# Expert hidden units produced already transposed, in three mixture-of-experts layers of a fused model

## What was changed

The up weights become the stationary operand and `xT` the moving one, so that the product comes out as hidden units by tokens: `hT` is written directly by the activation, and the turn of `h`, its copy and a pipeline stage are gone. The stationary pieces are read from a fixed buffer, `up_w`. In the gated layers a transfer from DRAM fills it for each step (128 x 1024 floats, 512 KB, three buffers); in layer 3 ScalarE and VectorE each copy two 128x128 pieces per step out of the weights in SBUF (two buffers), each reading the step's entry into a register. TensorE reads one entry per step, for the down weights. `Fori` is gone: all steps are written out on all engines.

```diff
-def in_slots(nc, eng, T, slot, first=2):
-    for k in range(first + 4):
+def in_slots(T, slot):
+    for k in range(T + 2):
         slot(0, k)
-    with eng.Fori(4, T - 4, 4) as s:
-        s = nc.s_assert_within(s, 4, T - 8, ...)
-        for k in range(first, first + 4):
-            slot(s, k)
-    for k in range(first, 6):
-        slot(T - 4, k)
...
-        h = sb("h", [P, 2, HID], F32)
+        up_w = sb("up_w", [P, 3, 2 * HID], F32) if m.gated else sb("up_w", [P, 2, HID], F32)
...
+        def copy_up(eng, copy, k, first, done):
+            need(eng, up_done, k - 1)
+            at = entry(eng, k)
+            for j in (first, first + 1):
+                last = copy(up_w[:, k % 2, P * j:P * j + P], weights[:, ds(field(at, j), P)])
+            last.then_inc(done, 1)
...
 # SyncE
+                def load_up(k):
+                    need(sp, up_done, k - 2)
+                    sp.dma_start(up_w[:, k % 3, :], arg[f"f{layer}_w"][:, ds(entry(sp, k), 2 * HID)]).then_inc(up_w_in[k % 3], 16)
...
                 def slot(s, k):
                     if alive(s, k, 3):
                         load(s, k + 3)
+                    if m.gated and alive(s, k, 2):
+                        load_up(k + 2)
                     if alive(s, k, -2):
                         store(s, k - 2)
...
 # TensorE (narrow_slot, which interleaved turns and products, goes too)
-                def gated_slot(s, k):
-                    e = held_entry(s, k) if alive(s, k) else None
+                def slot(s, k):
                     if alive(s, k, 1):
                         can_turn_x(s, k + 1)
-                        turn_x(k + 1, 0).then_inc(turned_x, 1)
+                        for j in range(m.per_step):
+                            last = turn_x(k + 1, j)
+                        last.then_inc(turned_x, 1)
+                    before = entry(pe, k - 1) if alive(s, k, -1) else None
                     if alive(s, k):
-                        can_up(s, k)
-                        nc.tensor.matmul(c.bank[k % 2][:, :], xT[:, k % 2, :], weights[:, ds(e, HID)], start=True, stop=True).then_inc(silu_go, 1)
-                    before = held_entry(s, k - 2) if alive(s, k, -2) else None
-                    early(s, k)
-                    if alive(s, k):
-                        nc.tensor.matmul(c.bank[2 + k % 2][:, :], xT[:, k % 2, :], weights[:, ds(e + HID, HID)],
-                                         start=True, stop=True).then_inc(up_done, 1)
+                        can_up(k)
+                        if m.gated:
+                            for j in range(4):
+                                last = nc.tensor.matmul(c.bank[k % 2][:, P * j:P * j + P], up_w[:, k % 3, P * j:P * j + P], xT[:, k % 2, :], start=True, stop=True)
+                            last.then_inc(silu_go, 1)
+                            for j in range(4):
+                                last = nc.tensor.matmul(c.bank[2 + k % 2][:, P * j:P * j + P], up_w[:, k % 3, HID + P * j:HID + P * j + P], xT[:, k % 2, :],
+                                                        start=True, stop=True)
+                        else:
+                            for j in range(4):
+                                last = nc.tensor.matmul(c.bank[k % 2][:, P * j:P * j + P], up_w[:, k % 2, P * j:P * j + P], xT[:, k % 2, P * j:P * j + P],
+                                                        start=True, stop=True)
+                        last.then_inc(up_done, 1)
                     if alive(s, k, -1):
-                        can_turn_h(s, k - 1)
+                        can_down(k - 1)
                         for j in range(4):
-                            last = turn_h(k - 1, j)
-                        last.then_inc(turned_h, 1)
-                    if alive(s, k, -2):
-                        can_down(s, k - 2)
...
+                            h = hT[:, (k - 1) % 2, P * j:P * j + P]
+                            if m.gated:
+                                last = nc.tensor.matmul(y_bank[k % 2][:, 0:P], h, weights[:, ds(before + (2 * HID + P * j), P)], start=(j == 0), stop=(j == 3))
+                            else:
+                                last = nc.tensor.matmul(y_bank[k % 2][:, P * j:P * j + P], h, weights[:, ds(field(before, j) + P, P)], start=True, stop=True)
                         last.then_inc(down_done, 1)
...
 # ScalarE
+                    if not m.gated and alive(s, k, 1):
+                        copy_up(act, nc.scalar.copy, k + 1, 0, up_w_act)
...
-                        nc.scalar.activation(h[:, k % 2, :], c.bank[k % 2][:, :], ACT.Relu).then_inc(h_done, 1)
-                def keep_h(s, k):
-                    act.wait_ge(turned_h, s + (k + 1))
-                    need(act, down_done, s + (k - 1))
-                    nc.scalar.copy(hT[:, k % 2, :], h_bank[:, :]).then_inc(hT_ready, 1)
+                        nc.scalar.activation(hT[:, k % 2, :], c.bank[k % 2][:, :], ACT.Relu).then_inc(hT_ready, 1)
...
 # VectorE
-                    v.tensor_tensor(h[:, k % 2, :], silu[:, k % 2, :], c.bank[2 + k % 2][:, :], ALU.mult).then_inc(h_done, 1)
+                    v.tensor_tensor(hT[:, k % 2, :], silu[:, k % 2, :], c.bank[2 + k % 2][:, :], ALU.mult).then_inc(hT_ready, 1)
...
                     if alive(s, k, 1):
                         keep_x(s, k + 1)
+                        if not m.gated:
+                            copy_up(dve, v.tensor_copy, k + 1, 2, up_w_dve)
```

More of the change, by code:

```diff
@@ L1927, in __init__ @@
         assert self.steps % 4 == 0 and self.tiles * P <= TABLE and self.tiles <= P
-def in_slots(nc, eng, T, slot, first=2):
-    for k in range(first + 4):
+def in_slots(T, slot):
+    for k in range(T + 2):
         slot(0, k)
-    with eng.Fori(4, T - 4, 4) as s:
-        s = nc.s_assert_within(s, 4, T - 8, skip_runtime_bounds_check_because="the loop goes by fours")
-        for k in range(first, first + 4):
-            slot(s, k)
-    for k in range(first, 6):
-        slot(T - 4, k)
 def experts_phase(c, layer, arg, routes=None):
@@ L1999, in experts_phase @@
         x_in_pool = [sem(f"x_in_pool{k}") for k in range(4)]
-        turned_x, xT_ready, up_done, silu_done, h_done = (sem(n) for n in ("turned_x", "xT_ready", "up_done", "silu_done", "h_done"))
-        turned_h, hT_ready, down_done, y_ready = (sem(n) for n in ("turned_h", "hT_ready", "down_done", "y_ready"))
+        up_w_in = [sem(f"up_w_in{k}") for k in range(3)]
+        up_w_act, up_w_dve = sem("up_w_act"), sem("up_w_dve")
+        turned_x, xT_ready, up_done, silu_done = (sem(n) for n in ("turned_x", "xT_ready", "up_done", "silu_done"))
+        hT_ready, down_done, y_ready = (sem(n) for n in ("hT_ready", "down_done", "y_ready"))
         stored = [sem(f"stored{k}") for k in range(4)]
         back_used = sem("back_used")
-        x_bank, h_bank, y_bank = c.bank[4], c.bank[6], (c.bank[5], c.bank[7])
+        x_bank, y_bank = c.bank[4], (c.bank[5], c.bank[7])
         def rows_of(table, s):
@@ L2019, in rows_at, with entry, field @@
             return c.rows3[ds(at, P), :]
+        def entry(eng, k):
+            at = eng.value_load(owner[0:1, k:k + 1])
+            if not m.gated:
+                return at
+            return nc.s_assert_within(at, 0, m.last * m.cols, skip_runtime_bounds_check_because="entries are clipped to the last expert")
+        def field(v, j):
+            shift = 6 * j - 8
+            e = ((v >> shift) if shift > 0 else (v << -shift)) & (63 * m.cols)
+            return nc.s_assert_within(e, 0, m.last * m.cols, skip_runtime_bounds_check_because="entries are clipped to the last expert")
         def alive(s, k, d=0):
@@ L2215, in slot @@
                         load(s, k + 3)
+                    if m.gated and alive(s, k, 2):
+                        load_up(k + 2)
                     if alive(s, k, -2):
                         store(s, k - 2)
+                if m.gated:
+                    load_up(0)
+                    load_up(1)
                 sp.wait_ge(c.scattered, 16 * (m.before + NT * K))
@@ L2221, in _ @@
                     load(0, k)
-                in_slots(nc, sp, T, slot, first=1)
+                in_slots(T, slot)
             @block.gpsimd
@@ L2238, in _ @@
                         load(0, k)
-                    in_slots(nc, pool, T, slot, first=1)
+                    in_slots(T, slot)
                     pool.wait_ge(routes.packing, 16)
@@ L2245, in _ @@
             def _(pe):
[L2246 to L2272, removed]
                 def can_turn_x(s, k):
@@ L2278, in can_turn_x, with can_up @@
                     need(pe, xT_ready, s + k)
[L2280 to L2290, removed]
+                def can_up(k):
+                    pe.wait_ge(xT_ready, k + 1)
+                    need(pe, hT_ready, k - 1)
+                    if m.gated:
+                        pe.wait_ge(up_w_in[k % 3], 16 * (k // 3 + 1))
+                    else:
+                        pe.wait_ge(up_w_act, k + 1)
+                        pe.wait_ge(up_w_dve, k + 1)
```

(84 more changed lines are left out.)

## The computation

```python
# layer 1 (top 1 of 8, 7 of them used) and layer 2 (top 2 of 8), hidden width 512
hid = jax.nn.silu(x @ w_gate[e]) * (x @ w_up[e])
y = hid @ w_down[e]
# layer 3 (top 4 of 64), hidden width 128
h = jnp.einsum('nd,kde->nke', xf, keys)
scores = jax.nn.relu(h) * gates[:, :, None]
out = jnp.einsum('nke,kev->nv', scores, values)
```

## Where the time went without the edit

| | before |
|---|---|
| median of 3 runs | 1439.2 us (1430.29 to 1440.43) |
| span of the profiled execution | 1440.3 us |
| TensorE busy (products) | 996.1 us, 69% |
| TensorE busy (weight loads) | 574.5 us, 40% |
| VectorE, ScalarE, GpSimd busy | 687.0, 505.3, 482.5 us |
| mean granted TensorE clock | 0.774 |
| DMA, mean over the span | 128 GB/s |

### Its profile

How to read it: one execution, slowest core, us unless ns; L and a number is a source line. 1 busy time by engine, 2 the same in 40 slices (tenths; PEclk the granted TensorE clock), 3 DMA queues, 4 the chain that set the end, 5 groups by cost and what they waited for, 6 DMA issues and landing times. The chain is left out here.

```text
span 1440.3 us, 22375 instructions
## 1 busy us (share of the span) xinstructions
PE 996.1 (69%) x6407; PEld 574.5 (40%) x6408; DVE 687.0 (48%) x2298; ACT 505.3 (35%) x1002; POOL 482.5 (34%) x756
## 2 busy tenths in 40 slices
PE   4699998769983699747888830999607851999300
PEld 1133333426563366522333320566405530777200
DVE  6588888262335133355556440333334982633222
ACT  2388787522211133124454410333205540323100
POOL 2422430034500400425454317000161575322475
PEclk7599999869955899955555655899857975899755
DMA  5254643299999211123443201111111111444212
GB/s 197 68 172 148 200 154 121 74 419 417 422 381 410 87 38 40 37 86 120 139 138 118 76 8 51 37 42 42 37 48 49 59 50 57 123 137 137 72 52 68
DMA packets 113711, 184.74 MB, mean 128 GB/s; under 512 B 13690, under 2 KB 86156, under 8 KB 103764
## 3 DMA queue, kind: packets, MB, share of 16 engines
q1 hardware_dynamic: 102340, 163.15, 32.4%
q0 software_dynamic: 9216, 18.89, 4.5%
q10 hardware_dynamic: 2064, 1.57, 0.3%
HBM read 66.78 MB, written 116.39 MB: 127 GB/s over the span
## 5 line engine op out<-in xcount | busy, mean ns | idle before, releaser
L665 DVE TENSOR_REDUCE a_neg_max<-bank 128x1 f32<-128x512 f32 x256 | 163.2, 684 | 46.9 <-PE bank L860 44.8
L725 ACT ACTIVATE wb<-bank 128x512 f32<-128x512 f32 x256 | 145.3, 599 | 49.5 <-PE bank L882 49.1
L2040 POOL DMA_INDIRECT e_back<-rows_out,e_pos x48 | 45.5, 948 | 240.8 <-DMA rows_out<-e_y 137.3
L2293 PE MATMUL bank<-ident,e_xs 128*128 128x128 f32 x192 | 56.0, 295 | 90.2 <-DMA e_xs<-rows_in 52.1
L660 DVE CUSTOM_DVE_ANT_0 bank<-bank,a_tri 128x128 f32<-128x128 f32 (+1 forms) x256 | 84.4, 388 | 61.3 <-PE bank L855 61.0
L882 PE MATMUL bank<-a_QS,a_KS 51*128 51x256 bf16 x512 | 93.8, 280 | 17.1 <-DMA a_QS<-a_m_rows 9.8
L860 PE MATMUL bank<-a_KS,a_QS 48*128 48x512 bf16 x256 | 98.9, 419 | 7.4 <-DMA a_QS<-a_q_dram 6.6
L2399 DVE COPY e_xT<-bank 128x128 f32<-128x128 f32 (+1 forms) x96 | 40.3, 419 | 112.2 <-PE bank L2293 110.5
L2031 POOL DMA_INDIRECT rows_in<-xn,e_pos x48 | 46.6, 970 | 134.8 <-SPq L1116 86.6
L2405 DVE TENSOR_TENSOR e_h<-e_silu,bank 128x512 f32<-128x512 f32 x64 | 44.1, 688 | 89.9 <-PE bank L2310 45.3
L900 PE MATMUL bank<-wb,a_V 128*9 128x256 f32 x1024 | 80.2, 387 | 7.4 <-ACT wb L725 5.8
(11 more groups left out here) (345 smaller groups left out, 2249.6 us busy)
## 6 DMA issues: line engine op xcount, KB each, us to landing
rows<-wb SPq DMA_DIRECT2D x17, 4096.0 KB, 29.9
rows_in<-wa SPq DMA_DIRECT2D x8, 1024.0 KB, 9.5
wa<-in_f_w SPq DMA_DIRECT2D x8, 1024.0 KB, 7.0
rows_out<-e_y SPq DMA_DIRECT2D x32, 256.0 KB, 2.4
a_KS<-a_k_dram SPq DMA_DIRECT2D x32, 192.0 KB
wa<-in_f_w SPq DMA_DIRECT2D x8, 768.0 KB, 7.2
wb<-in_f_w SPq DMA_DIRECT2D x8, 768.0 KB, 24.7
a_QS<-a_q_dram SPq DMA_DIRECT2D x56, 96.0 KB
```

The costliest lines, as they stand in the source:

```text
L665: nc.vector.tensor_reduce(least, a_bank[(2 * n + t) % 3][:, :], AX.X, ALU.max, negate=True).then_inc(max_done, 1)
L725: nc.scalar.activation(E[:, h % EBUFS, 512 * u:512 * u + 512], b_bank[u][:, :], ACT.Exp).then_inc(exp_done, 1)
L2040: pool.indirect_dma_start(out=back[:, n % BACK, :], out_offset=None, in_=rows_out[:, :], in_offset=bass.IndirectOffsetOnAxis(ap=pos[:, n:n ...
L2293: return nc.tensor.transpose(x_bank[:, P * j:P * j + P], xs[:, k % 4, P * j:P * j + P], c.ident[:, :])
```

## On the chip

Faster: a run takes 2.7% less time than it did.

The changed kernel takes 1399.51 us (median of 4 runs, 1389.89 to 1400.64), the kernel before 1434.74 us in the same comparison (1428.91 to 1440.43): ratio 0.9728, 95% interval 0.9691 to 0.9764. The profiled execution has a span of 1398.7 us, against 1440.3 us.

A forecast was written before the change was run, and what follows sets the result against it. TensorE was taken to bound the gated steps, and issue of entry reads to slow layer 3. From 1439 us, 19 us (64 gated steps) and 21 us (layer 3) came off: 1399 us, range 1370 to 1430.

The forecast's parts named there:

- Gated steps, arithmetic: Layers 1 and 2: TensorE needs 0.11 + 1.78 + 0.89 = 2.78 us a step, 0.38 us less.
- Gated steps, price of the transfers: Layers 1 and 2: 512 KB per step lands in 5 to 6 us, only just hidden by three buffers; 2.85 us per step.
- Layer 3, removal of the turns' TensorE time: Layer 3 steps: taking out four turns of h removes 0.44 us of TensorE time.
- Layer 3, reads behind queued products: Layer 3: 0.9 us a step is issue, entries read between short instructions; one entry read behind queued products, without the loop, helps.
- Layer 3, what holds it back: Layer 3: TensorE could reach 2.2 us, but VectorE's copies and register read and the loads of x hold it to 2.9.
- Layer 3, size: Layer 3: 32 steps, each 0.67 us shorter (3.57 to 2.9 us), give 21 us.
- The sum: Whole kernel: 1439 - 19 - 21 = 1399 us, with both gains reaching the end because the stages lie end to end.
- The rival, transfers landing after 10 us and layer 3 with half its gain: Gated steps take 4 us (54 us lost), layer 3 gains only 10 us: 1483 us; slower by over 1% given 0.10.

## Afterwards

### Why the prediction was right, and where its reasons were not

The direction was right. That the time was right to the microsecond (1399 said, 1399.5 measured) is luck: three terms were off and their errors cancelled, and the kernel before, taken as 1439 us, had a median of 1434.7 us in the comparison, so that 40 us were forecast and 35 us (by the medians) or 39 us (by the ratio) were won.

The main cause has two halves. In the gated layers 1 and 2, TensorE's time sets the step, and the four turns of h (128x128 pieces turned on TensorE) that are gone are the gain: from 3.16 to 2.79 us between one step's first up product and the next, and with four idle turns put back in the changed kernel the step is 3.23 us and the kernel takes 27 us more. In layer 3, where the larger gain lies, the turns are worth next to nothing (2.88 us a step with four idle turns put back, 2.86 us without). There a step fell from 3.57 to 2.86 us. Writing the steps out, with one entry read per step on TensorE, gave 0.44 us of it in the kernel before (3.13 us). The other 0.27 us come from SyncE's order, in which a store of y now hardly waits (7.4 us over the stage) and so no longer holds back the loads of x: with the turns still there and only that store put one step later, the written-out kernel went from 3.11 to 2.85 us a step.

- Gated steps, arithmetic: right. I summed 2.78 us from the turn of x, eight short up products at the pitch of the down products, and the down products; 2.79 us was measured. Splitting a long product into four short ones cost nothing to speak of, 1.79 against 1.72 us.
- Gated steps, price of the transfers: mis-sized in two ways. I expected 5 to 6 us to land, barely hidden, and added 0.07 us a step. They landed in 3.9 us in the median, and without them the steps are as long (2.72 and 2.74 us against 2.71 and 2.74 us). What I left out is the start: the first two transfers of 512 KB are issued ahead of the first x, which in layer 1 then reaches TensorE 4.5 us after its issue instead of 1.9 us, and each gated layer starts about 4.7 us later. So 19 us were forecast, 22.3 us were won from the first x to the last y and 9.5 us given back; with the change in the gated layers alone the kernel is 10 us faster (7 to 14).
- Layer 3, removal of the turns' TensorE time: the step of the prediction that failed. I counted 0.44 us for four turns among the gains. Four idle turns put back into the changed kernel change nothing to speak of there, 2.88 against 2.86 us, and the kernel before, with all its turns, runs at 2.85 us once the steps are written out, one entry is read per step at its head, and the store is issued one step later. The reason lies in two sums: TensorE's own work with the turns is 2.66 us, and SyncE's is 2.75 us.
- Layer 3, reads behind queued products: half right. Writing the steps out with one read per step took 3.57 to 3.13 us. Moving that read to a place where products are queued gave nothing more (3.11 us), because the loads of x had become the limit. Of the 0.9 us a step that I put down to TensorE's reads, 0.44 us came back this way; the loop's and the reads' shares of it were not separated.
- Layer 3, what holds it back: "the loads of x" was right; the other suspect, VectorE's copies, holds only the first three steps, 4.26 us each, where VectorE also prepares the gather. SyncE needs 2.75 us a step: two reads of row numbers, two loads and one store, in one order; from the fifth y on the measured step is 2.76 us. With the row numbers fixed the mean step falls from 2.86 to 2.62 us. With the steps written out and the old pipeline, y comes a stage later, SyncE waits for it with the loads still behind, and cannot make up the time. In the kernel before, as it was, this is not yet the limit: its store put one step later changed 3.57 to 3.52 us. The Trainium skill's page "Perfetto Trace Analysis", section DMA Optimizations, says that it may make sense to let one engine issue the inputs and another the outputs, above all where there are loops or control flow. The runs here show such a conflict, 0.26 us a step; moving the stores to another engine was not tried.
- Layer 3, size: 21 us forecast, 27.5 us measured from first xT to last y. The steps gave 31 × 0.71 = 22 us; the other 5.6 us lie ahead of them, from 14.2 to 8.6 us between the first xT and the first y, in a pipeline one stage shorter and without the turns. I had not counted the fill.
- The sum: +3.3 us more in the gated steps, -9.5 us at their starts, +6.5 us in layer 3: near zero against the forecast. A right total is no proof of its parts.
- The rival, transfers landing after 10 us and layer 3 with half its gain: neither happened.

### What to carry to other kernels

Price a removed instruction by the engine that sets the step in that stage: the same four turns were worth 0.43 us where TensorE was busy throughout and nothing where another engine's issue order was the limit. In an engine that issues both loads and stores, add up its own issue time, with register reads, and place a store so late in the order that it never waits for its data; a wait there is paid by the loads behind it. When bulk transfers join a queue that feeds a stage's first instruction, look at the start of the stage as well as at its steps.

### What the runs showed of the hardware

Transfers that kept the DMA engines 84% busy, at 236 to 238 GB/s, did not lengthen the gated steps once the pipeline was full (2.71 and 2.74 us with them, 2.72 and 2.74 us without). The loads of x beside them landed in 3.5 us in place of 1.8 us and still came in time. And a step of SyncE with two loads from register addresses, their two register reads and a store costs 2.75 us; with fixed addresses two loads take 1.0 us together instead of 1.5 us:

```profile
1251.00 0.43 SPq L2223 DMA_DIRECT2D rows_out<-e_y  x1
1251.47 1.17 SPq L2219 DMA_DIRECT2D e_xs<-rows  x2
1253.39 0.37 SPq L2223 DMA_DIRECT2D rows_out<-e_y  x1
1253.81 0.99 SPq L2219 DMA_DIRECT2D e_xs<-rows  x2
```

That is the timeline of the run with fixed rows; the first load starts 0.4 to 0.5 us after the start of the store, where the changed kernel needs 1.2 us.
